# The router score, the query and key chunks and the turns of the second x at other places in a step's order

### What does this kernel compute?

```python
# layer 1: 64-row blocks, a row sees blocks at most 2 away
q, k, v = (split_heads(x @ W) for W in (Wq, Wk, Wv))
attn = softmax(einsum('bhsd,bhtd->bhst', q, k) * 128 ** -0.5 + mask)
x = layernorm(x + merge_heads(einsum('bhst,bhtd->bhsd', attn, v)) @ Wo)
# layer 2: the reference splits "hidden_states" in B batches of T rows
scores = x @ w_router
idx = sort(top_k(scores, T // 8))
h = rms_norm(x[b, idx]) * ln1_w          # then q, k, v with bias and rope, causal attention over all 256 rows
x1 = x[b, idx] + attention(h) @ wo
mlp = silu(h2 @ w_gate) * (h2 @ w_up) @ w_down      # h2 = rms_norm(x1) * ln2_w
gated = gate * (x1 + mlp) + (1 - gate) * x[b, idx]  # gate = sigmoid(selected scores)
x = layernorm(x + x.at[b, idx].set(gated))
```

### What was edited?

The router score of layer 1 becomes a job of its own (`lnscore`) that is put at the end of a step, through a new state "last" and a second `tick` for that state alone; the row is entered in `normed`, which `choose` reads, only then. `choose` of the first batch lets one more step pass between the prefix sums and the finder. The second half of a query or key chunk goes ahead of the step's scores at i = 3 of every head, and at all odd i in the first four groups of batch 1. The turns of the second x go from behind the weighing of values to a place behind the scores; the last four use bank y in place of proj1. The diff:

```diff
@@ -289,7 +289,8 @@
             wsplitV=dict(S=("hi",), V=("lo",)),
             wsplitG=dict(S=("hi",), G=("lo",)),
             ln=dict(V=("stats", "moments"), G=("var", "rstd", "shift")),
-            lnorm=dict(S=("row",), V=("score",)),
+            lnorm=dict(S=("row",)),
+            lnscore=dict(V=("score",)),
             pl=dict(V=("stats", "moments"), G=("var", "rstd", "twice", "shift")),
             plnorm=dict(S=("row",)),
             ot=dict(S=("hi",), V=("lo",)),
@@ -497,8 +498,11 @@
             job("ln", b, t)
             yield
             y_stored[t].plan(b)
-            hold("products", ("lnorm", b, t), V_, "lnorm", b, t, "score")
             job("lnorm", b, t)
+
+            yield "last"
+            hold("products", ("lnscore", b, t), V_, "lnscore", b, t, "score")
+            job("lnscore", b, t)
             normed.append((b, t))
             if b + 1 == NB:
                 plain.append(finish_plain(b, t))
@@ -557,6 +561,8 @@
             if tail:
                 for _ in range(FIND_STEPS):
                     yield "choose"
+            else:
+                yield "choose"
             while not (tail or bank1_free[0]):
                 yield "choose"
             take(("find", b), V_, "find", b, "index")
@@ -687,16 +693,16 @@
 
 
 
-        FLOW = {None: 0, "choose": 0.5, "res": 0.7, "resh": 0.8, "o2": 1, "av2": 2, "at2": 3, "an2": 4, "as2": 5, "p2t": 6,
+        FLOW = {None: 0, "last": 0.3, "choose": 0.5, "res": 0.7, "resh": 0.8, "o2": 1, "av2": 2, "at2": 3, "an2": 4, "as2": 5, "p2t": 6,
                 "p2r": 7, "p2": 8}
         running = []
 
         def begin(gen):
             running.append([gen, next(gen)])
 
-        def tick(*later):
+        def tick(*later, only=None):
             for entry in sorted(running, key=lambda entry: FLOW[entry[1]]):
-                if entry[1] in later:
+                if entry[1] in later or (only and entry[1] != only):
                     continue
                 entry[1] = next(entry[0], running)
                 if entry[1] is running:
@@ -744,6 +750,10 @@
             was_loaded = loaded_to[0]
             bank1_free[0] = 4 <= r < 11 and G not in (NG - 1,)
             if u < END:
+
+                ahead = i == 3 or i % 2 == 1 and NG <= G < NG + 4
+                if ahead:
+                    next(qk_gen, None)
                 scores(H, i)
                 if i == 0:
                     qk_gen = project_qk(H, "k", 1)
@@ -753,13 +763,15 @@
                     qk_gen = project_qk(H + 1, "q", 0)
                 if i == 6 and H + 1 < NHEADS:
                     qk_gen = project_qk(H + 1, "k", 0)
-                if qk_gen:
+                if qk_gen and not ahead:
                     next(qk_gen, None)
                 if H == NH - 2 and i >= 2:
                     load_x(1, i - 2)
             if u == END - 4:
                 for _ in range(HOMES):
                     load_home()
+            if H == NH - 1:
+                turn_x(1, i, "proj1" if i < 4 else "y")
             tick("p2r")
             if r >= 12 and G + 1 < NB * NG:
                 project_v(G + 1, r - 12)
@@ -774,7 +786,6 @@
             if u >= 3 and u - 3 < END:
                 weigh_values(*divmod(u - 3, TT))
             if H == NH - 1:
-                turn_x(1, i, "proj1")
                 if i < TT - 6:
                     load_x(1, i + 6)
             if 4 <= r < 12 and 1 <= G and u < END:
@@ -797,6 +808,7 @@
                 job("ubias")
                 load_ln("work0", 0, V_, "rinh", NB - 1, "h")
                 begin(routed_in(0))
+            tick(only="last")
             if u == END:
                 begin(choose(1))
             if u >= END - 1:
@@ -996,7 +1009,7 @@
                     b, q = key
                     to = bank_of["rows", b, q]
                     pe.wait_ge(*freed(to, "rows", b, q))
-                    pe.wait_ge(*V_.at("lnorm", b, 2 * q + 1, "score"))
+                    pe.wait_ge(*V_.at("lnscore", b, 2 * q + 1, "score"))
                     for a in range(2):
                         c = b * TT + 2 * q + a
                         ins = e.transpose(bank[to][:, a * P:(a + 1) * P], spread(score[:, c:c + 1], P), ident[:])
@@ -1437,20 +1450,20 @@
                     b, t = key
                     i = t % 2
                     dve.wait_ge(*(V_.at("out", b * NG + NG - 1, t, "sum") if kind == "ln"
-                                  else V_.at("lnorm", b, t, "score")))
+                                  else V_.at("lnscore", b, t, "score")))
                     dve.wait_ge(*freed(f"moments{i}", kind, b, t))
                     after(e.bn_stats(bn_out[i][:], yacc[:, t, :]), kind, b, t, "stats")
                     e.bn_aggr(mv[i][:], bn_out[i][:]).then_inc(*V_.inc(kind, b, t, "moments"))
 
-                elif kind == "lnorm":
+                elif kind == "lnscore":
                     b, t = key
-                    i, row = t % 2, yacc[:, t, :]
+                    row = yacc[:, t, :]
                     dve.wait_ge(*S_.at("lnorm", b, t, "row"))
-                    dve.wait_ge(*freed("products", "lnorm", b, t))
+                    dve.wait_ge(*freed("products", "lnscore", b, t))
                     dve.wait_ge(*router_loaded.at())
                     c = b * TT + t
                     e.tensor_tensor_reduce(products[:], row, router[:], 1.0, 0.0, ALU.mult, ALU.add, score[:, c:c + 1]
-                                           ).then_inc(*V_.inc("lnorm", b, t, "score"))
+                                           ).then_inc(*V_.inc("lnscore", b, t, "score"))
 
                 elif kind in ("count", "tie"):
                     b, a = key[:2]
```

### What does the profiler show before the change?

The page is one execution under the profiler, slowest core; times in us unless marked ns, Lnnn a source line. Parts: engine busy times, 40 slices in busy tenths (PEclk is TensorE's granted clock), DMA queues, the critical chain, the costliest instruction groups (busy, mean ns, idle before and its releaser), DMA issues.

```text
span 1371.9 us, 19013 instructions
## 1 busy us (share of the span) xinstructions
PE 1290.8 (94%) x7296; PEld 1097.2 (80%) x7296; DVE 791.8 (58%) x2219; ACT 605.3 (44%) x1422; POOL 247.6 (18%) x234
## 2 busy tenths in 40 slices
PE   6999999999999999988999999999999948999897
PEld 5888989898989898877798979898989834445696
DVE  4556565556565656566666756655565657542244
ACT  4544444454444444444454434354444433334353
POOL 2111111111111201023120212020211121000086
PEclk9999999999999999999999999999999979999898
DMA  5110100010111102022310101010101035555063
GB/s 167 41 32 16 47 30 33 32 32 31 32 32 47 62 1 77 1 100 70 123 47 16 47 27 47 16 47 16 47 16 46 24 137 188 192 194 169 0 192 131
DMA packets 62411, 89.34 MB, mean 65 GB/s; under 512 B 3232, under 2 KB 36000, under 8 KB 62320
## 3 DMA queue, kind: packets, MB, share of 16 engines
q1 hardware_dynamic: 61904, 86.81, 19.3%
q0 software_dynamic: 416, 1.31, 0.3%
HBM read 79.20 MB, written 8.91 MB: 64 GB/s over the span
## 4 chain that ended last, share of the span: by engine, by line
PE 75%; DVE 13%; ACT 6%; issue 2%; DMA 2%; POOL 2%; SPq 0%; ACTq 0%; POOLq 0%; DVEq 0%
PE proj L872 34%; PE y L872 11%; PE s L872 8%; PE o L872 8%; DVE arena L1343 6%; PE tp L951 4%; PE proj L880 3%; PE s L880 3%; ACT arena L1142 3%; ACT prob L1180 2%; DVE prob L1378 1%; PE o L880 1%; DVE bn_out L1442 1%; POOL arena L1651 1%; DVE yacc L1428 1%
## 5 line engine op out<-in xcount | busy, mean ns | idle before, releaser
L872 PE MATMUL proj<-arena 128*128 128x256 f32 (+1 forms) x3456 | 633.6, 333 | 8.5 <-DVE arena L1343 8.2
L872 PEld LDWEIGHTS proj<-arena 128*128 128x128 f32 x3456 | 531.2, 190 | 72.0 <-DVE arena L1343 13.1
L1180 ACT ACTIVATE prob<-prob,stat 128x384 f32<-128x384 f32 (+1 forms) x256 | 150.9, 590 | 488.7 <-DVE stat L1378 488.7
L1651 POOL TENSOR_TENSOR arena<-wraw,arena 128x1024 fp32r<-128x1024 f32 x75 | 182.1, 2438 | 861.7 <-ACT arena L1142 861.6
L1343 DVE TENSOR_TENSOR arena<-proj,arena 128x512 fp32r<-128x512 f32 (+1 forms) x266 | 148.0, 562 | 305.4 <-ACT arena L1142 304.3
L872 PE MATMUL s<-arena 128*128 128x384 f32 (+2 forms) x870 | 194.0, 336 | 11.1 <-DVE arena L1343 11.1
L872 PE MATMUL y<-arena 128*128 128x512 f32 x762 | 199.2, 397 | 0.5 <-DVE yacc L1428 0.5
L872 PE MATMUL o<-arena 128*128 128x256 f32 (+2 forms) x960 | 197.0, 325 | 0.7 <-DVE arena L1343 0.6
L1343 DVE TENSOR_TENSOR arena<-tp,arena 128x384 fp32r<-128x384 f32 (+2 forms) x257 | 133.6, 520 | 82.1 <-ACT arena L1142 81.8
L872 PEld LDWEIGHTS s<-arena 128*128 128x128 f32 x870 | 150.3, 189 | 29.9 <-DVE arena L1343 16.3
L1142 ACT ACTIVATE arena<-proj 128x512 fp32r<-128x512 f32 (+1 forms) x266 | 127.9, 488 | 95.1 <-PE proj L872 87.5
(11 more groups left out here) (151 smaller groups left out, 692.3 us busy)
## 6 DMA issues: line engine op xcount, KB each, us to landing
wraw<-in_L_attn_Wq SPq DMA_DIRECT2D x16, 512.0 KB, 3.4
wraw<-in_L_attn_Wk SPq DMA_DIRECT2D x16, 512.0 KB, 3.3
wraw<-in_L_attn_Wv SPq DMA_DIRECT2D x16, 512.0 KB, 3.3
wraw<-in_L_attn_Wo SPq DMA_DIRECT2D x16, 512.0 KB, 3.7
late<-in_L_ffn_wq SPq DMA_DIRECT2D x16, 512.0 KB, 4.9
late<-in_L_ffn_wo SPq DMA_DIRECT2D x16, 512.0 KB, 3.9
yacc<-in_L_attn_hidden_states SPq DMA_DIRECT2D x16, 256.0 KB, 3.0
y_dram<-yacc SPq DMA_DIRECT2D x16, 256.0 KB, 3.1
```

The source lines that it names most:

```text
L872: ins = e.matmul(out_ap, l[a], r[b], start=first and i == 0 and j == 0, stop=final and i == n - 1 and j == 2, skip_group_check=skip)
L1180: e.activation(prob[s][:, 0:n], prob[s][:, 0:n], ACT.Exp, bias=stat[:, 4 * s + 1:4 * s + 2], scale=-1.0, accum_out=stat[:, 4 * s + 2:4 * s ...
L1651: e.tensor_tensor(lo, wraw[n % RAW_SLOTS][:], hi.bitcast(F32), ALU.subtract).then_inc(*G_.inc("wsplit", n, "lo"))
```

### How fast was the old version?

| what | value |
|---|---|
| time, median of 3 runs | 1372.7 us (1372.36 to 1375.48) |
| the profiled execution: time, span | 1373.61 us, 1371.9 us |
| TensorE matmul busy | 1290.8 us (94%) |
| VectorE busy | 791.8 us (58%) |
| ScalarE busy | 605.3 us (44%) |
| GpSimd busy | 247.6 us (18%) |
| chain that ended last, share of TensorE | 75% |
| chain that ended last, share of VectorE | 13% |
| mean granted TensorE clock | 0.981 |

### Faster or slower?

Faster: a run takes 1.7% less time than it did.

The changed kernel took 1349.2 us (median of 4 runs, 1348.49 to 1349.26), against 1372.53 us for the kernel before in the same job: ratio 0.9826, 95% interval 0.9814 to 0.9837. The profiled execution spans 1347.5 us where that of before spans 1371.9.

What follows compares the result with a forecast made beforehand. The prediction took TensorE to bound the kernel where the change acts. Its terms summed as 1372.7 - 9 - 5 - 5 + 2 = about 1356 us, range 1348 to 1366.

Steps and rivals of the forecast that it cites:

- the score at the end of the step: First batch's normalization: late score, earlier turns and odd steps' query/key halves first win back about 9 of TensorE's 12.7 us.
- the score matmul's wait for the query chunk: Score matmuls of both batches: the chunk comes about one matmul group earlier, about 5 us back from 4.4 and 2.1.
- the finder: Row finder's wait for place marks: one step of delay hides 3.0 us of waiting and 2 of low clock, about 5.
- the loss at the end: Selection at the end: second batch's scores usable one tick later, 1 to 3 us lost if on the path.
- The other side: Halves ahead delay each fourth score in 32 heads; 0.5 us reaching the transposes costs 16 us: about 1378 us; slower: 0.04.

### Why the forecast came out right in the time and wrong in a term

The time forecast, 1356 us with a range of 1348 to 1366, held 1349.2 us, near its lower end. Not all of the terms behind it held. In what follows steps 128 to 152 are those in which the first batch's rows are normalized.

**The main cause.** The order of the query and key halves against the scores made the kernel faster. With the second half ahead of the scores at i = 3 of every head, and nothing else, the kernel took 1359.3 us against 1374.2; without the halves ahead at the other odd steps of the first four groups of batch 1 the changed kernel took 1359.1 us instead of 1349.2. The rows show how. In the kernel before VectorE handled the scores of a step first and then stood idle until ScalarE had rounded the chunk:

```profile
601.10 0.55 DVE L1378 CUSTOM_DVE_ANT_0 prob<-s,band 128x384 f32<-128x384 f32 x1
601.58 0.08 DVE L1378 DVE_READ_ACCUMULATOR2_ANT stat<- 128x1 f32 x1
602.92 0.69 DVE L1343 TENSOR_TENSOR arena<-proj,arena 128x512 fp32r<-128x512 f32 x1 [1.26 <-ACT arena L1142]
603.52 0.68 DVE L1442 BATCH_NORM_STATS2 bn_out<-yacc 128x6 f32<-128x512 f32 x1
```

After, the chunk is rounded while VectorE ends the step before, and the scores and the statistics follow without a gap:

```profile
589.41 0.69 DVE L1356 TENSOR_TENSOR arena<-proj,arena 128x512 fp32r<-128x512 f32 x1
590.01 0.55 DVE L1391 CUSTOM_DVE_ANT_0 prob<-s,band 128x384 f32<-128x384 f32 x1
590.48 0.08 DVE L1391 DVE_READ_ACCUMULATOR2_ANT stat<- 128x1 f32 x1
590.48 0.69 DVE L1455 BATCH_NORM_STATS2 bn_out<-yacc 128x6 f32<-128x512 f32 x1
```

TensorE waits for these chunks. Its waits in steps 128 to 152 (total us, times, longest), in the changed kernel without the odd halves ahead and then in the changed kernel, fall from 9.3 to 4.4 us:

```profile
PE proj L885 <- DVE arena L1356: 6.6, 9, 2.3
PE s L885 <- DVE arena L1356: 2.7, 3, 1.1
...
PE proj L885 <- DVE arena L1356: 2.9, 5, 0.8
PE s L885 <- DVE arena L1356: 1.5, 2, 1.1
```

The idle time of an odd step, 1.26 us in most, cost time only where VectorE had the normalization's work as well: the odd halves were worth 7.0 us in steps 128 to 152 (6.7 us shorter than before with them, 0.3 us longer without) and 0.1 us or less in steps 152 to 180, where they stand ahead too but no rows are normalized, although without them VectorE stood idle there as long, 1.15 to 1.42 us.

**The step that failed: the score at the end of the step.** One term of the forecast, about 9 of the 12.7 us that TensorE lost around the normalization, was to come from the late score, the earlier turns and the odd halves together, and its ground was that VectorE waited 16.6 us for ScalarE's rows ahead of the score. For the score the sign was wrong. With the score put back in its old place, all else changed, the kernel took 1343.3 us, 6 us less, and steps 128 to 152 were 11.4 us shorter than before instead of 6.7. The wait named the row, but VectorE's next instruction needs the rounded probabilities, which ScalarE writes in the 0.36 to 0.47 us behind the row. With the score put back VectorE's waits for ScalarE in these steps are

```profile
DVE products L1464 <- ACT yacc L1238: 16.6, 8, 2.2
DVE arena L1355 <- ACT arena L1154: 12.8, 13, 1.9
```

and with the late score 33.0 us of the second kind alone: the 16.6 us went over to the next instruction. The score's 0.69 us, part of which had run beside ScalarE's work, came to stand ahead of the next step's chunk, where VectorE waits for nobody. TensorE's waits for the chunks show it: 4.4 us with the late score (the rows above), and with the score put back only

```profile
PE proj L884 <- DVE arena L1355: 0.7, 3, 0.3
```

Two of the eight late scores met a subtraction of GpSimd as well and took over 2 us, GpSimd first. Behind the first of them TensorE waited for the chunk:

```profile
598.12 2.39 POOL L1664 TENSOR_TENSOR arena<-wraw,arena 128x1024 fp32r<-128x1024 f32 x1 [3.69 <-ACT arena L1155]
...
598.85 2.22 DVE L1465 CUSTOM_DVE_ANT_0 products<-yacc,router 128x512 bf16<-128x512 f32 x1
...
601.73 0.79 PE L885 MATMUL s<-arena 128*128 128x384 f32 x3 [1.09 <-DVE arena L1356]
```

The score has two inputs in SBUF, and it ends 0.6 us behind GpSimd's instruction; with 64 columns in place of 512 it took 1.75 us at the same spot. The Trainium skill, "SBUF — State Buffer", section "SBUF: two separate sides", says that such an instruction of VectorE and one of GpSimd share a port as an exclusive lock, where the later one blocks in full. The 2.22 and 1.75 us beside 0.68 and 0.22 us agree. With the score put back, the same subtraction of GpSimd met subtractions of VectorE that read one of their inputs from a bank of TensorE's, and these kept their usual 0.68 us:

```profile
597.96 2.39 POOL L1663 TENSOR_TENSOR arena<-wraw,arena 128x1024 fp32r<-128x1024 f32 x1 [3.69 <-ACT arena L1154]
...
598.92 0.68 DVE L1355 TENSOR_TENSOR arena<-proj,arena 128x512 fp32r<-128x512 f32 x1
```

How the 4.7 us divide is known in part. Steps 139 and 150, in which TensorE waits behind the two held scores, account for 1.0 and 2.0 us of them. The score's length accounts for less: 64 columns in place of 512 made steps 128 to 152 3.2 us shorter at the end of the step and 2.3 us in the old place, 0.9 us apart, and with 64 columns in both places the late one still cost 3.8 us. A clean division stays open: in the old place GpSimd held another instruction of VectorE, the scaling of the probabilities (2.63 us instead of 0.42), which the late score and the narrow one both escaped, and no run moved GpSimd's subtractions.

**Mis-sized: the score matmul's wait for the query chunk.** About 5 us were forecast, from 4.4 and 2.1 us of recorded waits, because the half ahead at i = 3 gives the next scores their chunk one matmul group earlier. The steps outside the turns, the normalization and the finder (0 to 120, 152 to 180, 184 to 248) became 11.6 us shorter. Where a wait of 0.34 us was recorded, 0.5 us went with it, and each group gave 0.1 us more at its other i = 3. Once the price was much higher: behind the longest wait, 1.76 us in the first group, the granted clock of the kernel before fell.

```profile
66.00:70.20 4.20, 2.44 (x15) 1.92 (x13) 2.91 (x8) 2.92 (x6) 2.35 (x1) 1.00 0.03 11
70.20:74.00 3.80, 3.80 (x15) 3.32 (x16) 1.37 (x5) 0.71 (x2) 0.00 (x0) 0.64 0.43 142
```

The eighth column is the granted clock: 1.00, then a mean of 0.64 between its two levels, and steps 0 to 16 became 3.6 us shorter with the wait gone.

**Right: the finder.** TensorE's finder matmuls waited there for the place marks that VectorE makes from the prefix sums, and one step of delay was to hide that. The forecast was 5 us, 3.0 of waiting and 2 at the lower clock; steps 180 to 184 became 5.9 us shorter in every run that has the extra step of delay. No run has the delay alone: with the halves at i = 3 and nothing else these steps were already 1.3 us shorter, the wait as long as before and the clock low for a shorter time. That the clock takes its part was shown in the kernel before by filler matmuls in the wait: the clock behind stayed at 1.00 instead of 0.50, and from the finder to the scores of step 184 it was 10.96 us instead of 13.56. The filler itself ran over by about 1.4 us, so the run's time did not show it. The Trainium skill, "TensorE: Matmul & The Clock Gate", section "What's actually happening", says that the engine's own activity releases a throttle between 1.2 and 2.4 GHz; the 0.50 and 1.00 of the two kernels agree.

**Not shown: the loss at the end.** The 2 us that the later selection of the second batch should cost can't be seen. The stretch from step 248 to the end was 1.4 us longer, but also 1.4 and 2.6 us longer in two runs that left that part as before; and in two with the score put back, whose ends are the same, it was 0.2 us shorter and 1.8 us longer. The turns of the second x, counted within the 9 us, made steps 120 to 128 1.5 us shorter, where the halves at i = 3 alone made them 0.8 us longer; no run undid the turns alone.

**The other side** was 1378 us, if the delayed scores came through to the transposes. Steps 16 to 120 became 4.1 us shorter, so they don't.

The 9 us of the first term came near the 8.2 us measured in steps 120 to 152 by luck: the late score, whose wait was its ground, cost 4.7 us, and the order of the halves made up for it there (the odd halves are worth 7.0 us beside the late score, and the halves at i = 3 alone made these steps 3.3 us shorter than before). The total was 6.8 us too high, about what the query chunk's term was short: 11.6 us for 5.

### What carries over to other kernels?

A wait in the trace names the instruction that stood there, not the work that would flow if it stood elsewhere: before moving it, look at what the next instruction of that engine waits for, and whether the same producer writes that too. Look also at what stands at the new place: here the moved instruction came ahead of work that TensorE waits for, and twice it met an instruction of another engine that held it for over 1.5 us. Price a wait of TensorE by the starts of equal work on both sides of it, since what follows a wait, a lower clock above all, can cost almost as much again as the wait (here 2.6 us behind 3.0).

### What did the hardware show that was not expected?

The granted clock fell behind waits of 1.76 and 3.0 us. Behind the same wait of 3.00 us in the finder it cost 2.6 us in one kernel, and in another, with the same work but other steps ahead, the finder's four steps were 1.3 us shorter. A VectorE instruction over 64 columns took 1.75 us beside a GpSimd subtraction of 2.39 us, and 0.22 us by itself. A late score that started together with such a subtraction, at 609.62 us, took its usual 0.68 us. In the kernel before, an instruction of VectorE with a single large input took 2.62 us instead of 0.42 beside the first of two such subtractions in a row:

```profile
622.07 2.62 DVE L1387 TENSOR_SCALAR prob<-prob,stat 128x384 f32<-128x384 f32 x1
...
622.10 4.82 POOL L1651 TENSOR_TENSOR arena<-wraw,arena 128x1024 fp32r<-128x1024 f32 x2 [3.56 <-ACT arena L1142]
```
